# A decoder of two layers on eight cores: causal softmax by pairs of heads, experts' counts in PSUM, tempered products on VectorE

## The chip, the cores and the metric

One Trainium2 chip, all 8 cores. Every core runs the same program on its own 4 of the 32 sequences (the router's statistics need all 32, so layer 0 is computed for all of them on every core). The metric is the time of one execution on the slowest core, in microseconds, lower is better; the median of several runs stands for a kernel.

## What is computed

`x` is (32, 64, 128): 32 sequences of 64 tokens, width 128, 16 heads of 8. There are two layers, each with self attention, cross attention to a context and a feed-forward part, each on a layer norm of `x` and added to it:

```python
x = x + L0_attn(layernorm(x))                   # softmax(q k / sqrt 8) v
x = x + L0_xattn(layernorm(x), ctx, ctx)
x = x + L0_ffn(layernorm(x))                    # router, 8 experts, top 2, one shared
x = x + L1_attn(layernorm(x))                   # causal, "wide": keys and queries 128 wide per head
x = x + L1_xattn(layernorm(x), ctx, ctx)        # softmax with a learned temperature per head
x = x + L1_ffn(layernorm(x))                    # ternary weights, 8-bit activations, convolution
```

The three parts that the change touches:

```python
# L0_ffn: the mean weight of an expert over ALL tokens that chose it
cnt = m.sum(); wmean = (topw * m).sum() / maximum(cnt, 1)
out = out + where(sel[:, None], y * wmean, 0)
# L1_attn
y = einsum('bnd,hde->bhne', x, Wkqv) + bkqv     # k and q of 128, v of 8, per head
A = einsum('bhnd,bhmd->bhnm', q, k) / sqrt(128)
A = softmax(where(tril, A, -inf)); sa = einsum('bhnm,bhmd->bnhd', A, v); return sa @ Wp + bp
# L1_xattn
feats = [mean(scores), mean(max(scores)), mean(var(probs))]; log_t = clip(mlp(feats))
attn = softmax(qk / (2 * exp(log_t))); out = nan_to_num(attn) @ V
```

## The kernel before

The kernel is written with a hand-made order: five engine programs (TensorE `pe`, VectorE `dve`, ScalarE `act`, GpSimd `pool`, SyncE for the loads), and semaphores between them. Each engine runs its list in the written order, so a wait holds all that is behind it on that engine. `s.q.at(n)` in a wait means "n increments of q have been made in this stage".

Layer 0 runs over all 16 tiles of 128 tokens as a pipeline of 16 items (8 pairs of tiles, two attentions). Then each core goes on with its own two tiles (256 tokens, 4 sequences): the tail of the experts, the causal attention (`wide_*`), the tempered cross attention (`tempered_*`), the convolved feed-forward (`convolved_*`). PSUM is eight banks of 512 columns: psS[0], psS[1], psT[0], psT[1], psO, psV, psK, psQ. `keep_clock(pe, n)` issues n matmuls whose result nobody reads.

**Tail of the experts.** `pe_counts` (L987) sums the choices of all tokens per tile and expert into psK. `dve_tally` (L976 to L981) normalises the weights with its intermediates in psO; `pe_total` (L993) sums them. `dve_mean` reduces the counts (L1005), clamps them at 1 (L1006), takes the reciprocal (L1007), multiplies with the weights (L1013) and scales the down weights of the experts (L1019). `pe_down` (L1032) waits for that. GpSimd meanwhile multiplies the hidden activations with the masks of the chosen experts (`pool_masked`, L964). For the next attention, `maps_pe` (L531) computes the products of query and key weights of four heads at a time into `mapbank`: psS[1], psQ, psK, psS[0]; the one in psK waits until the counts have been read.

**Causal attention.** Keys are never formed: the query of a head is the projection of x by its map (L345, `pe_project`, two heads per pair n = 0..7, three slots psK, psQ, psT[1]), copied by ScalarE with a bias (`act_wide_queries`, L618), and the scores are that query times x transposed (L607; L675 for the last two pairs). A group g is four heads, two pairs. The scores of a group fill one of two banks, psS[g % 2]; each pair of the last group has a bank of its own. `pool_cmask` (L640) adds the causal mask and a bias per row (`rowterm`, L631) into one of two buffers. VectorE's `dve_wide_softmax` for a group of 512 columns: scores plus mask into `shifted` in SBUF (L651), maximum of each row (L653), subtraction (L655); `dve_last_softmax` does the same for the pairs of the last group, 256 columns each (L686, L688, L690). The exponential is ScalarE's (L415, L695). TensorE transposes the probabilities (L422, L703), ScalarE copies them to SBUF (L428, L709), TensorE multiplies them with the values (L452, L718) into psO, and VectorE divides by the row sums (L461, L467). `dve_values` (L378) lays out the values. `dve_context` lays out the values of the next stage's context (L756), sums the keys (L759), and forms constants for that stage (L760, L762, L841, L842), all in front of `dve_rowterm`.

**Tempered attention.** When the inverse temperature `over_t` is there (L885), `temper` (L821) multiplies the four groups of `shifted` with it: groups 0, 2 and 3 on VectorE, group 1 on GpSimd. Then exponentials (L415), transposes, copies (ScalarE L428 for groups 0 and 2, VectorE L434 for 1 and 3) and values follow.

Of the kernel before, what the change touches and what calls it, by code (L numbers as in the profile page):

```python
# [93 lines left out]
def build(nc, x_in, ctx_in, packs_in, out):  # L94

    at, width = offsets()
    with ExitStack() as ctx:
# [168 lines left out]
        counts = psK[:, TOK:TOK + TILES * E8]  # L266
        O = psO[:, 0:2 * H * VW].rearrange("p (a h v) -> p a h v", a=2, h=H)
# [168 lines left out]
        def pe_values(pe, a, g):  # L436
# [5 lines left out]
            if a is not E2:  # L442
                pe.wait_ge(s.pT.sem, s.pT.at(g + 1))
# [73 lines left out]
        def maps_pe(pe, banks):  # L517

            for k in banks:
# [75 lines left out]
        def pe_wide_scores(pe, a, g):  # L595

            s = a.s
            for n in (2 * g, 2 * g + 1):
# [35 lines left out]
        def pool_cmask(pool, a):  # L634
# [3 lines left out]
            for g in range(G):  # L638
                wait(pool, s.masked, g - 1)
# [3 lines left out]

        def dve_wide_softmax(dve, a, g):

            s = a.s
            sh = shifted[:, g, :].rearrange("p (r m) -> p r m", m=S)
            mx = rowmax[:, g, :, :].rearrange("p t h -> p (t h)")
            dve.wait_ge(s.scores.sem, s.scores.at(HG * g + HG))
            dve.wait_ge(s.cmask.sem, s.cmask.at(g + 1))  # L650
            nc.vector.tensor_tensor(shifted[:, g, :], psS[g % 2][:, :], cmask[:, g % 2, :], ALU.add).then_inc(s.masked.sem, 1)  # L651
            dve.wait_ge(s.masked.sem, s.masked.at(g + 1))
            nc.vector.tensor_reduce(mx, sh, AX.X, ALU.max).then_inc(s.rowmax.sem, 1)  # L653
            dve.wait_ge(s.rowmax.sem, s.rowmax.at(g + 1))
            nc.vector.tensor_tensor(sh, sh, bc(mx, 2, S), ALU.subtract).then_inc(s.shift.sem, 1)  # L655
# [3 lines left out]
        def half_of(t, j):  # L659

            return t.rearrange("p (t h m) -> p t h m", t=2, m=S)[:, :, 2 * j:2 * j + 2, :]

        def pe_last_scores(pe, a):

            s = a.s
            for j in range(2):
                n = 2 * LAST + j
                if j == 0:
                    pe_project(pe, a, n + 1)
                pe.wait_ge(s.q.sem, s.q.at(2 * n + 2))  # L670
                wait(pe, s.masked, LAST - 1 + j)
                for h in (2 * n, 2 * n + 1):
                    for b in range(PB):
                        o, c = 64 * (b % 2), (b // 2) * 256 + (h % HG) * S
                        last = nc.tensor.matmul(psS[1 - j][o:o + 64, c:c + S], qh[:, h % 4, b * S:(b + 1) * S],  # L675
# [3 lines left out]
        def dve_last_softmax(dve, a, j):  # L679

            s = a.s
            sh = half_of(shifted[:, LAST, :], j)
            mx = rowmax[:, LAST, :, 2 * j:2 * j + 2]
            dve.wait_ge(s.scores.sem, s.scores.at(HG * LAST + 2 * j + 2))
            dve.wait_ge(s.cmask.sem, s.cmask.at(G))
            nc.vector.tensor_tensor(sh, half_of(psS[1 - j][:, :], j), half_of(cmask[:, LAST % 2, :], j), ALU.add).then_inc(s.masked.sem, 1)  # L686
            dve.wait_ge(s.masked.sem, s.masked.at(G + j))
            nc.vector.tensor_reduce(mx, sh, AX.X, ALU.max).then_inc(s.rowmax.sem, 1)  # L688
            dve.wait_ge(s.rowmax.sem, s.rowmax.at(G + j))
# [1683 lines left out]
```

## Time and profile before

| | |
|---|---|
| median of 3 runs | 228.13 us (225.61 to 228.21) |
| the profiled execution | 228.39 us |
| its span on the slowest core | 226.6 us (cores 222.7 to 226.6) |
| TensorE busy | 210.6 us, 93% of the span |
| VectorE busy | 151.1 us, 67% |
| ScalarE busy | 132.8 us, 59% |
| GpSimd busy | 122.2 us, 54% |
| chain that ended last | TensorE 64%, VectorE 15%, GpSimd 6%, ScalarE 6% |

TensorE's busy time contains the fillers of `keep_clock`, and busy shares are means over stages with different limits. For a change in one stage the order of the instructions in that stage, and what each waits for, says more. A row of the timeline below gives the start in us from the span's start, the time from the start of the first to the end of the last of the instructions merged in the row, engine, line, operation, output and inputs, their shapes, and how many; in square brackets stand idle time in front and what ended it. Two rows of one engine can overlap by some 0.1 to 0.2 us, as the end of one instruction covers the start of the next.

### The profile page before, as it was taken

How to read it: one execution, taken by the hardware profiler on the slowest of the kernel's cores; microseconds unless marked ns; L12 is line 12 of the kernel's file. 1: busy time of each engine (PE TensorE's matmuls, PEld its weight loads, DVE VectorE, ACT ScalarE, POOL GpSimd, SP SyncE). 2: the span in 40 equal slices, each digit the busy share in tenths (PEclk: the TensorE clock that was granted, in tenths of full speed). 3: DMA queues.
4: the chain of work that ended last, by engine and by line, in shares of the span. 5: the costliest groups of instructions: out<-in, count | busy, mean ns of one | idle time of the engine just before them, and what ended most of it. 6: DMA issues, size and time to landing. Idle time of an engine off the chain costs nothing.

```text
span 226.6 us, 8299 instructions; the slowest of 8 cores (222.7 to 226.6 us)
## 1 busy us (share of the span) xinstructions
PE 210.6 (93%) x3468; PEld 150.0 (66%) x3468; DVE 151.1 (67%) x415; ACT 132.8 (59%) x259; POOL 122.2 (54%) x169
## 2 busy tenths in 40 slices
PE   8697989999999999999999999999999898888895
PEld 5454666666676777776777667598677666657653
DVE  4546744988888988868667737785788138754633
ACT  2545655777566887776567546475468227672052
POOL 8588876888888887996564110341740066320100
PEclk9999967999999999999999999999999999999999
DMA  4435354453342000000000000000000000000000
GB/s 94 166 135 166 118 171 105 141 160 104 90 147 61 4 3 3 3 4 3 3 3 6 3 3 3 0 3 0 3 3 3 3 0 0 3 0 3 0 0 23
DMA packets 3636, 9.86 MB, mean 43 GB/s; under 512 B 400, under 2 KB 1296, under 8 KB 3600
## 3 DMA queue, kind: packets, MB, share of 16 engines
q1 hardware_dynamic: 3600, 9.34, 13.7%
q8 instruction: 27, 0.44, 0.8%
q14 instruction: 9, 0.07, 0.1%
HBM read 9.21 MB, written 0.13 MB: 41 GB/s over the span
## 4 chain that ended last, share of the span: by engine, by line
PE 64%; DVE 15%; POOL 6%; ACT 6%; issue 5%; DMA 2%; SPq 0%; POOLq 0%; ACTq 0%; DVEq 0%
PE psO L1893 12%; PE psS L1829 8%; PE psT L1838 6%; PE psK L345 6%; PE psV L1816 3%; PE psS L345 3%; DMA x<-x_tiles 2%; PE psK L338 2%; PE psQ L345 2%; DVE maxes L1650 2%; PE psV L1921 2%; PE psO L452 2%; PE psK L1788 1%; POOL kx L2086 1%; PE psT L345 1%
## 5 line engine op out<-in xcount | busy, mean ns | idle before, releaser
L1650 DVE TENSOR_REDUCE maxes<-psS 128x16 f32<-128x1024 f32 x32 | 39.0, 1218 | 16.1 <-PE psS L1829 15.9
L1829 PE MATMUL psS<-kx,qT 32*64 32x256 f32 x512 | 35.6, 390 | 0.6 <-DVE maxes L1650 0.5
L2086 POOL TENSOR_TENSOR kx<-kT,w_A 128x1024 f32<-128x1024 f32 x15 | 28.4, 1893 | 14.2 <-ACT kT L2016 14.1
L1838 PE MATMUL psT<-qx,kT 32*64 32x256 f32 x512 | 34.3, 381 | 0.0
L2097 POOL TENSOR_TENSOR qx<-qT,w_A 128x1024 f32<-128x1024 f32 x16 | 30.3, 1893 | 2.5 <-PE psT L1838 2.5
L2024 ACT ACTIVATE shifted<-psT 128x1024 f32<-128x1024 f32 x16 | 16.4, 1022 | 14.0 <-PE psT L1838 14.0
L2024 ACT ACTIVATE probs<-psT 128x1024 f32<-128x1024 f32 x16 | 16.4, 1023 | 10.9 <-PE psT L1838 10.8
L1838 PEld LDWEIGHTS psT<-qx,kT 32*64 32x64 f32 x512 | 20.2, 134 | 3.4 <-issue 0.2
L1829 PEld LDWEIGHTS psS<-kx,qT 32*64 32x64 f32 x512 | 16.4, 132 | 7.2 <-issue 4.9
L1893 PEld LDWEIGHTS psO<-vbd,probs 128*64 128x64 f32 x512 | 17.0, 143 | 5.9 <-issue 5.9
L1601 ACT ACTIVATE xn<-x,in_shift,in_rstd 128x128 f32<-128x128 f32 x32 | 14.0, 485 | 9.8 <-POOL in_shift L1594 9.7
L1893 PEld LDWEIGHTS psO<-vbd,shifted 128*64 128x64 f32 x512 | 16.2, 138 | 5.2 <-issue 4.9
L1893 PE MATMUL psO<-vbd,probs 128*64 128x18 f32 x512 | 18.6, 216 | 0.0
L338 PE MATMUL psK<-ones 128*128 128x256 bf16 x124 | 16.1, 273 | 2.7 <-DVE esums L807 1.7
L1893 PE MATMUL psO<-vbd,shifted 128*64 128x18 f32 x512 | 17.8, 212 | 0.1
L318 POOL TENSOR_TENSOR rstd<-vareps,minus_half 128x2 f32<-128x2 f32 x3 | 2.1, 697 | 27.9 <-DVE vareps L312 27.9
L338 PE MATMUL psO<-ones 128*128 128x256 bf16 x91 | 14.5, 308 | 1.0 <-POOL plus_round L2175 1.0
L338 PEld LDWEIGHTS psK<-ones 128*128 128x128 bf16 x124 | 11.4, 99 | 5.2 <-DVE esums L807 2.2
L1846 PE MATMUL psT<-maxT,maxsel 32*64 32x512 bf16 x128 | 13.3, 403 | 0.6 <-ACT probs L2024 0.6
L2035 ACT ACTIVATE vbd<-psV 64x256 f32<-64x256 f32 x32 | 12.6, 395 | 2.0 <-PE psV L1816 1.6
L1670 DVE TENSOR_TENSOR maxT<-psQ,w_A 128x512 bf16<-128x512 bf16 x16 | 11.0, 685 | 3.4 <-PE psQ L1880 3.3
L1584 POOL TENSOR_SCALAR c_vareps<-c_mv 128x2 f32<-128x2 f32 x8 | 1.7, 214 | 21.3 <-DVE c_mv L1576 21.3
(357 smaller groups left out, 465.3 us busy)
## 6 DMA issues: line engine op xcount, KB each, us to landing
w_D<-weights_D SPq DMA_DIRECT2D x4, 477.5 KB, 3.6
w_F<-weights_F SPq DMA_DIRECT2D x3, 512.0 KB, 3.7
context<-ctx_T SPq DMA_DIRECT2D x2, 512.0 KB, 3.6
w_D<-weights_D SPq DMA_DIRECT2D x2, 477.0 KB, 4.5
w_C<-weights_C SPq DMA_DIRECT2D x2, 418.5 KB, 3.3
x<-x_tiles SPq DMA_DIRECT2D x1, 640.0 KB, 6.8
w_C<-weights_C SPq DMA_DIRECT2D x1, 419.0 KB, 3.3
x<-x_tiles SPq DMA_DIRECT2D x3, 128.0 KB, 5.4
```

The source lines that it names most:

```text
L338: nc.tensor.matmul(bank[:, 0:2 * P], halves[:, 0:P], halves, start=True, stop=True)
L345: last = nc.tensor.matmul(to[r, :], stationary[:, r], moving, start=start, stop=stop)
L1601: nc.scalar.activation(b.xn[:, a, :], src(a), ACT.Identity, bias=b.shift[:, a, :], scale=b.rstd[:, a, :]).then_inc(n.normed.sem, 1)
L1650: nc.vector.tensor_reduce(maxes[:, k % 2, 2 * half:2 * half + 2, 0:2 * HG], psSS[:, :].rearrange("p (g r m) -> p g r m", g=2, m=S), AX.X, ...
L1829: last = nc.tensor.matmul(psS[g % 2][o:o + 64, (b // 2) * 256:(b // 2) * 256 + 256], qT4[rows_of(g), k % 4, batch(b)], kx2[rows_of(g), k % ...
L1838: last = nc.tensor.matmul(psT[g % 2][64 * e:64 * e + 64, n * 256:n * 256 + 256], kT4[rows_of(g), k % 4, batch(b)], qx2[rows_of(g), k % 2, ...
L1846: nc.tensor.matmul(psT[g % 2][64 * e:64 * e + 64, :], maxsel[rows_of(g), e, :], maxT[rows_of(g), k % 2, :, :, :].rearrange("p n h q -> p ( ...
L1893: last = nc.tensor.matmul(psO[64 * n:64 * n + 64, head * 2 * VW:(head + 1) * 2 * VW], ring[:, g, n * 256 + h * S:n * 256 + h * S + S], vbd ...
L2024: nc.scalar.activation(probsTring[k % 2][:, 2 * half:2 * half + 2, :].rearrange("p g n -> p (g n)"), psTT[:, :], ACT.Exp, scale=DH ** -0.5 ...
L2035: nc.scalar.activation(vbd3[r, k % 3, :, :, e, 0:DH], psV[r, 0:2 * D].rearrange("p (t h d) -> p t h d", t=2, d=DH), ACT.Copy).then_inc(t.v ...
L2086: nc.gpsimd.tensor_tensor(kx2[:, k % 2, :, :], bc(kT4[:, k % 4, :], 1, HG), bc(w("headmask"), 2, TOK), ALU.mult).then_inc(t.kx.sem, 1)
L2097: nc.gpsimd.tensor_tensor(qx2[:, k % 2, :, :], bc(qT4[:, k % 4, :], 1, HG), bc(w("headmask"), 2, TOK), ALU.mult).then_inc(t.qx.sem, 1)
```

## The change

- `dve_mean`: the sum of the counts and its clamp are written to columns of psK behind the counts (`chosen_sum`) instead of to `total` in SBUF; the reciprocal reads them there. The map in psK therefore waits for 8 steps of the route instead of 6.
- Causal softmax: all eight pairs go one by one through `dve_pair_softmax`, with three banks in turn (psS[0], psS[1], psO). The sum with the mask is written back to the scores' bank; maximum and subtraction read PSUM, and only the shifted scores go to SBUF. Scores of pair n wait for the subtraction of pair n - 3.
- ScalarE copies the queries of pairs 4 to 7 without an exponential between them; the exponentials of groups 1 and 2 follow. TensorE transposes group 0 ahead of the last pair's scores; four fillers go, the other three move ahead of the first values. The copy of group 2's transposes moves to VectorE. The constants of the context move behind it.
- The four products with the temperature are all on VectorE.

```diff
+        chosen_sum = psK[:, TOK + TILES * E8:TOK + TILES * E8 + E8]
@@ act_exp
-            if a is not E2 or g == 0:
-                act.wait_ge(a.s.shift.sem, a.s.shift.at(g + 1))
-            elif g == 1:
-                act.wait_ge(a.s.shift_1.sem, a.s.shift_1.at(1))
-            else:
-                act.wait_ge(a.s.shift.sem, a.s.shift.at(g))
+            act.wait_ge(a.s.shift.sem, a.s.shift.at(2 * g + 2 if a is causal else g + 1))
@@ maps_pe
-                    pe.wait_ge(c.route.sem, c.route.at(6))
+                    pe.wait_ge(c.route.sem, c.route.at(8))
@@ pe_wide_scores
-                if n == 2 * g:
-                    wait(pe, s.masked, g - 1)
+                wait(pe, s.shift, n - 2)
...
-                        last = nc.tensor.matmul(psS[g % 2][o:o + 64, c:c + S], qh[:, h % 4, b * S:(b + 1) * S],
+                        last = nc.tensor.matmul(score_bank(n)[o:o + 64, c:c + S], qh[:, h % 4, b * S:(b + 1) * S],
@@ pool_cmask
-                wait(pool, s.masked, g - 1)
+                wait(pool, s.masked, 2 * (g - 1))
@@
+        def score_bank(n):
+
+            return (psS[0], psS[1], psO)[n % 3]
@@ pe_last_scores
+                else:
+                    pe_transpose(pe, a, 0)
                 pe.wait_ge(s.q.sem, s.q.at(2 * n + 2))
-                wait(pe, s.masked, LAST - 1 + j)
+                wait(pe, s.shift, n - 2)
@@ in place of dve_wide_softmax and dve_last_softmax
+        def dve_pair_softmax(dve, a, n):
+
+            s = a.s
+            g, j = n // 2, n % 2
+            scores = half_of(score_bank(n)[:, :], j)
+            mx = rowmax[:, g, :, 2 * j:2 * j + 2]
+            dve.wait_ge(s.scores.sem, s.scores.at(2 * n + 2))
+            dve.wait_ge(s.cmask.sem, s.cmask.at(g + 1))
+            nc.vector.tensor_tensor(scores, scores, half_of(cmask[:, g % 2, :], j), ALU.add).then_inc(s.masked.sem, 1)
+            dve.wait_ge(s.masked.sem, s.masked.at(n + 1))
+            nc.vector.tensor_reduce(mx, scores, AX.X, ALU.max).then_inc(s.rowmax.sem, 1)
+            dve.wait_ge(s.rowmax.sem, s.rowmax.at(n + 1))
+            nc.vector.tensor_tensor(half_of(shifted[:, g, :], j), scores, bc(mx, 3, S), ALU.subtract).then_inc(s.shift.sem, 1)
@@ dve_context: what follows the sum of the keys is a function of its own
+        def dve_context_constants(dve):
+
             nc.vector.tensor_scalar(querybias[:], w("groupmask"), w("E_bq"), None, ALU.mult).then_inc(e.querybias.sem, 1)
@@ dve_mean
-            then(nc.vector.tensor_reduce(total[:], counts.rearrange("p (t e) -> p e t", e=E8), AX.X, ALU.add))
-            then(nc.vector.tensor_scalar(total[:], total[:], 1.0, None, ALU.max))
-            then(nc.vector.reciprocal(total[:], total[:]))
+            then(nc.vector.tensor_reduce(chosen_sum, counts.rearrange("p (t e) -> p e t", e=E8), AX.X, ALU.add))
+            then(nc.vector.tensor_scalar(chosen_sum, chosen_sum, 1.0, None, ALU.max))
+            then(nc.vector.reciprocal(total[:], chosen_sum))
@@ wide_pe
-            for g in (0, 1):
-                pe_transpose(pe, a, g)
-            keep_clock(pe, 4, psV)
+            pe_transpose(pe, a, 1)
             pe_transpose(pe, a, 2)
+            keep_clock(pe, 3, psV)
             for g in (0, 1):
                 pe_values(pe, a, g)
-            keep_clock(pe, 3, psV)
             pe_last_transpose(pe, a, 0)
@@ wide_act
-            act_wide_queries(act, a, (4, 5))
-            act_exp(act, a, 1)
-            act_wide_queries(act, a, (6, 7))
-            act_exp(act, a, 2)
+            act_wide_queries(act, a, range(4, 8))
+            for g in (1, 2):
+                act_exp(act, a, g)
             for g in (0, 1):
                 act_probsT(act, a, g)
-            act_last_exp(act, a, 0)
-            act_probsT(act, a, 2)
-            act_last_exp(act, a, 1)
+            for j in range(2):
+                act_last_exp(act, a, j)
@@ wide_dve
-            dve_wide_softmax(dve, a, 0)
-            dve_values(dve, a)
-            for g in range(1, LAST):
-                dve_wide_softmax(dve, a, g)
-            for j in range(2):
-                dve_last_softmax(dve, a, j)
+            for n in range(2 * G):
+                dve_pair_softmax(dve, a, n)
+                if n == 1:
+                    dve_values(dve, a)
+            dve_probsT(dve, a, 2)
+            dve_context_constants(dve)
@@ tempered_dve
             for g in range(G):
-                if g != 1:
-                    temper(dve, nc.vector, g, E2.s.shift)
+                temper(dve, g)
@@ gpsimd program
-            temper(pool, nc.gpsimd, 1, E2.s.shift_1)
```

## Rows read from the trace of the kernel before

**Rows 1.** Cores: span from first to last instruction, mean granted TensorE clock.

```profile
core 1: 226.6 us, clock 0.985
core 2: 222.7 us, clock 1.000
```

**Rows 2.** Chain that ended last, 170 to 179 us: start, length, engine, output, line.

```profile
170.80 1.56 ACT qh L618 x4
...
173.09 1.02 PE psT L422 x8
174.11 0.44 PE psV L338 x4
...
177.26 0.38 PE psT L703 x2
...
178.10 0.44 PE psO L718 x8
```

**Rows 3.** Timeline of all engines, tail of the experts, 151.2 to 154 us.

```profile
149.97 2.50 POOL L964 TENSOR_TENSOR hidden<-probs,hidden 128x512 f32<-128x512 f32 x2 [3.88 <-ACT probs L955]
...
151.53 0.96 DVE L1006 TENSOR_SCALAR total<-total 128x8 f32<-128x8 f32 x1
...
151.90 0.29 PE L993 MATMUL psO<-tally,ones 128*128 128x8 f32 x2
...
152.04 1.14 PE L531 MATMUL psK<-w_D 128*128 128x128 f32 x8
...
152.53 0.20 DVE L1007 RECIPROCAL total<-total 128x8 f32<-128x8 f32 x1
152.77 0.34 DVE L1013 TENSOR_TENSOR expertmean<-total,psO 64x4 f32<-64x4 f32 x2
...
153.58 0.68 PE L1032 MATMUL psV<-w_C,hidden 128*128 128x128 f32 x4 [0.40 <-DVE w_C L1019]
```

**Rows 4.** Timeline of VectorE, its steps with PSUM operands just before.

```profile
149.91 0.18 DVE L978 TENSOR_SCALAR psO<-psO 128x16 f32<-128x16 f32 x1
150.12 0.26 DVE L979 RECIPROCAL tok<-psO 128x16 f32<-128x16 f32 x1
```

**Rows 5.** Timeline of all engines, causal attention, 160 to 175 us.

```profile
160.26 1.53 DVE L760 TENSOR_SCALAR querybias<-w_A,w_E 128x4 f32<-128x4 f32 x1
...
161.21 0.62 PE L625 MATMUL psT<-biasmaps,xT 128*128 128x16 f32 x4
...
162.67 0.64 PE L607 MATMUL psS<-xT,qh 128*64 128x64 f32 x16
162.81 2.04 POOL L640 TENSOR_TENSOR cmask<-w_D,rowterm 128x512 f32<-128x512 f32 x2 [1.05 <-DVE rowterm L631]
...
164.69 0.69 DVE L651 TENSOR_TENSOR shifted<-psS,cmask 128x512 f32<-128x512 f32 x1 [1.96 <-PE psS L607]
...
166.97 0.87 DVE L378 TENSOR_TENSOR vbd<-psV,w_D 64x256 f32<-64x256 f32 x2
...
170.34 1.03 PE L345 MATMUL psQ<-xT,maps 128*64 128x256 f32 x8
...
172.61 0.42 DVE L686 TENSOR_TENSOR shifted<-psS,cmask 128x256 f32<-128x256 f32 x1
...
173.52 0.43 DVE L690 TENSOR_TENSOR shifted<-shifted,rowmax 128x256 f32<-128x256 f32 x1
...
173.86 0.42 DVE L686 TENSOR_TENSOR shifted<-psS,cmask 128x256 f32<-128x256 f32 x1
```

**Rows 6.** Timeline of all engines, products with the temperature, 200 to 202 us.

```profile
200.56 2.74 DVE L821 TENSOR_TENSOR tempered<-shifted,over_t 128x512 f32<-128x512 f32 x3 [0.95 <-ACT over_t L885]
200.60 1.55 POOL L821 TENSOR_TENSOR tempered<-shifted,over_t 128x512 f32<-128x512 f32 x1 [5.88 <-ACT over_t L885]
201.28 0.63 ACT L415 ACTIVATE tempered<-tempered 128x512 f32<-128x512 f32 x1 [0.83 <-DVE tempered L821]
...
202.18 1.18 ACT L415 ACTIVATE tempered<-tempered 128x512 f32<-128x512 f32 x2 [0.27 <-POOL tempered L821]
```

More of the change, by code:

```diff
@@ L441, in pe_values @@
                 pe.wait_ge(ready.sem, ready.at(2))
-            if a is not E2:
-                pe.wait_ge(s.pT.sem, s.pT.at(g + 1))
+            if a is causal:
+                ready = s.pT_odd if g == 2 else s.pT
+                pe.wait_ge(ready.sem, ready.at(1 if g == 2 else g + 1))
             elif g % 2 == 0:
@@ L642, in pool_cmask @@
                                         bc(rowterm[:, :, HG * g:HG * g + HG], 3, S), ALU.add).then_inc(s.cmask.sem, 1)
[L644 to L655, printed above, removed]
         LAST = G - 1
@@ L674, in pe_last_scores @@
                         o, c = 64 * (b % 2), (b // 2) * 256 + (h % HG) * S
-                        last = nc.tensor.matmul(psS[1 - j][o:o + 64, c:c + S], qh[:, h % 4, b * S:(b + 1) * S],
+                        last = nc.tensor.matmul(score_bank(n)[o:o + 64, c:c + S], qh[:, h % 4, b * S:(b + 1) * S],
                                                 xT[:, b * S:(b + 1) * S], start=True, stop=True)
                     last.then_inc(s.scores.sem, 1)
-        def dve_last_softmax(dve, a, j):
+        def dve_pair_softmax(dve, a, n):
             s = a.s
[L682 to L689, printed above, removed]
-            nc.vector.tensor_tensor(sh, sh, bc(mx, 3, S), ALU.subtract).then_inc(s.shift.sem, 1)
+            g, j = n // 2, n % 2
[8 more added lines that the diff above has]
+            nc.vector.tensor_tensor(half_of(shifted[:, g, :], j), scores, bc(mx, 3, S), ALU.subtract).then_inc(s.shift.sem, 1)
         def act_last_exp(act, a, j):
-            act.wait_ge(a.s.shift.sem, a.s.shift.at(G + j))
+            act.wait_ge(a.s.shift.sem, a.s.shift.at(2 * LAST + j + 1))
             nc.scalar.activation(half_of(a.probs[:, LAST, :], j), half_of(a.exponents[:, LAST, :], j), ACT.Exp,
@@ L712, in pe_last_values @@
         def pe_last_values(pe, a, j):
-            pe.wait_ge(a.s.pT.sem, a.s.pT.at(G + j))
+            pe.wait_ge(a.s.pT.sem, a.s.pT.at(LAST + j))
             hp = 2 * LAST + j
@@ L815, in act_keep, with temper @@
                                  rowmax[:].rearrange("p g t h -> p t g h"), ACT.Copy).then_inc(e.kept.sem, 1)
-        def temper(engine, instructions, g, done):
-            engine.wait_ge(E1.s.shift.sem, E1.s.shift.at(g + 1))
-            engine.wait_ge(e.over_t.sem, e.over_t.at(1))
-            instructions.tensor_tensor(tempered[:, g, :].rearrange("p (t h m) -> p t h m", t=2, m=S),
+        def temper(dve, g):
+            dve.wait_ge(e.over_t.sem, e.over_t.at(1))
+            nc.vector.tensor_tensor(tempered[:, g, :].rearrange("p (t h m) -> p t h m", t=2, m=S),
                                        shifted[:, g, :].rearrange("p (t h m) -> p t h m", t=2, m=S),
-                                       bc(over_t[:, :, HG * g:HG * g + HG], 3, S), ALU.mult).then_inc(done.sem, 1)
+                                       bc(over_t[:, :, HG * g:HG * g + HG], 3, S), ALU.mult).then_inc(E2.s.shift.sem, 1)
         def dve_variance(dve):
@@ L2126, in build @@
             "pack": "D", "scale": D ** -0.5, "exponents": shifted, "probs": probs, "n": norm_signals(),
-            "s": signals(f"xT:1 q_ps:{H // 2} q:{H} scores:{H} row_ps:1 row:1 cmask:{G} masked:{G + 1} rowmax:{G + 1} shift:{G + 1} exp:{G + 1} "
-                         f"v_ps:1 v:2 pT:{G + 1} " + weighing), "tbank": (psT[0], psT[1], psK, psQ)})
+            "s": signals(f"xT:1 q_ps:{H // 2} q:{H} scores:{H} row_ps:1 row:1 cmask:{G} masked:{2 * G} rowmax:{2 * G} shift:{2 * G} exp:{G + 1} "
+                         f"v_ps:1 v:2 pT:{G} pT_odd:1 " + weighing), "tbank": (psT[0], psT[1], psK, psQ)})
         E1 = named({
```

2 lines of the change are left out of this document (1 added, 1 removed).

## Prediction

> **What bounds the kernel now.** I read the spans of the cores first [rows 1]. Core 1 sets the time with 226.6 us; core 2 runs the same program in 222.7 us at a full granted clock. The profiled execution took 228.39 us, so 1.8 us lie around the span, and the median of the runs is 228.13 us, 0.26 us less. Next I followed the chain of work that ended last, in order of time [rows 2], to see which engine sets the end in each of the three places that the diff touches. In the tail of the experts it passes through VectorE's mean and ends on TensorE, which stands idle for 0.40 us before the down projection [rows 3]. In the causal attention it goes through VectorE's softmax only at the start; towards the end it is ScalarE's copies of the queries, then TensorE's own list of transposes, fillers and values [rows 2]. In the products with the temperature it passes from ScalarE through GpSimd [rows 6]. The rest of the span (the sixteen pipelined items of layer 0, up to 140 us, and the last feed-forward) has no instruction that the diff changes.
>
> **Experts' counts.** `dve_mean` clamps eight counts in 0.96 us (L1006), although the same kind of instruction on a PSUM tile of twice the width takes 0.18 us (L978) [rows 3, 4]. The reason stands in the row of GpSimd: its two products L964 start at 149.97 and last 2.50 us together, to 152.47; L1006 ends at 152.49. The clamp, SBUF to SBUF, waits for GpSimd; L978 and L979 ran at 149.91 and 150.12, beside the first of those products, and did not wait, having PSUM operands. In the new kernel the sum, the clamp and the input of the reciprocal are in psK. Clamp 151.53 to 151.71, reciprocal (0.26, L979) from 151.74 to 152.00. Then `dve_mean` waits for the weights' total of L993, which ends at 151.90 + 0.29 = 152.19, so the product L1013 starts at about 152.23 instead of 152.77. TensorE's down projection followed L1013 by 153.58 - 152.77 = 0.81 us; now it could start at 153.04.
>
> The cost is a later fence: `maps_pe` may overwrite psK only after eight steps of the route instead of six, that is after the reciprocal at 152.00 and not after the sum at 151.50. The maps L531 in psK started at 152.04, so with the signal's way (0.05 to 0.1) they start at about 152.1. Queued behind them on TensorE is the down projection. L531 lasts 1.14 to its modelled end, 0.14 of which or so overlaps what follows (a start at 153.0 to 153.24). I take the down projection at 153.13: **-0.45**. From both sides: -0.54 if nothing else binds, and +0.25 if the clamp stays at 0.96, because then the fence opens at 152.75 (clamp to 152.49, reciprocal 0.26) and L531 slips by 0.75 with only 0.40 of idle time and 0.1 of tail to absorb it.
>
> **Start of the causal softmax.** Until now group 0 (four heads) starts at 164.69, behind the scores of its second pair [rows 5]. Pair 0's scores end at 162.67 + 0.64 = 163.31. The mask for it needs `rowterm`, which stood on VectorE behind the context constants, among them L760, of the clamp's kind and 1.53 us long for four elements a row. These constants move behind the softmax: TensorE's row products end at 161.21 + 0.62 = 161.83, so `rowterm` (0.2, as L978) is there at about 162.1, and the first mask (half of 2.04, 1.02), which it released at 162.81, is done at about 163.2 instead of 163.83. So pair 0 starts at about 163.4, bound by its scores, 1.3 us earlier. The moved constants cost L760's short form (0.2, as L978), and about 1 us with their others, in the gap of VectorE between the last shift and the reciprocal that waits for the values. GpSimd is idle there, so L760 has no reason to be 1.53 long; if it were, the constants would end 1.3 us later than I put them, which is about when the reciprocal wants VectorE.
>
> **Length of the softmax.** One pair costs, by the last two pairs of the old kernel, 173.86 - 172.61 = 1.25 us from start to start (0.42 each, with the waits between) [rows 5]. Eight pairs take 10.0 us, plus 0.1 for the last end, and `dve_values` 0.9 (L378, 0.87) [rows 5]: from 163.4 to 174.4. The old one ended at 173.86 + 1.25 + 0.1 = 175.2. So splitting four groups in eight pairs costs more instructions (24 against 15) but starts earlier, has no idle time, and its two-input instructions no longer read two SBUF tiles beside GpSimd. From pair 1 on, VectorE is the slower of the two (pair 1's scores end at 164.6, just when it wants them), and TensorE is never held by the three banks: pair 6 needs pair 3's shift, done at 169.4, and its scores start past 171.
>
> The masked scores are now written to and read from PSUM. The rows of this shape show no extra cost: L686, PSUM source, 0.42; L690, SBUF source, 0.43 [rows 5]. But of two small reciprocals the one with a PSUM source is dearer (L979, 0.26; L1007, 0.20) [rows 3, 4]. I take 0, by the same shape, and 0.06 for each of the 16 instructions that change their source as the other end: 0.96 us, a rival below. The Trainium skill ("VectorE: DVE Perf Modes", section "The TRN2 errata — SBUF-src ops pay a fixed extra latency per instruction") gives a fixed part of 120 cycles for a PSUM source against 58 for an SBUF source; by it, an estimate, the softmax would end 1.0 us later than by the rows of its own shape, at 175.4.
>
> **End of the causal stage.** What counts is TensorE's list. ScalarE no longer stands in front of pair 6 and 7's queries with the exponential of group 1: TensorE's projection 7 starts at 170.34 and ends at 171.37, and the two pairs' four copies (1.56 in the chain [rows 2]) can be over at 172.2 instead of 172.36. Its exponentials of groups 1 and 2 come behind them: group 1 at 172.2 to 172.8 (0.63, L415 [rows 6]). That is a new wait: the transpose of group 1 waits for it, until 172.86. Old order: both transposes, four fillers (0.44), third transpose, values and so on from 173.02 or so to the last transpose at 177.26, 4.17 us after 173.09 [rows 2]. Of that list the fillers (0.44) and group 0's transpose (half of 1.02, 0.51), which moves ahead of pair 7's scores into the wait for the query copy, go: 3.22 us are left. 172.86 + 3.22 = 176.1 for the last transpose instead of 177.26. The last values followed it by 178.10 - 177.26 = 0.84, a round trip through ScalarE, which stays. Against -1.15 I set 0.15 for the third transpose, which waits for the second exponential behind the first: **-1.0**. Under this list VectorE has to hand over three things: the shift of pair 7 at 174.4, so that both half exponentials (0.42 each) are over at 175.1 and wanted only at 176.1; the copy of group 2's transposes, now its own (0.69, the form of 512 elements), from 174.4 to 175.1, wanted at about 175.6; and the constants, over at 176.3, ahead of a reciprocal wanted at 177.4. The tightest leaves 0.5 us. ScalarE loses that copy. Bounds: -1.15 with no wait for the exponentials, and -0.5 if VectorE's instructions are 0.06 dearer (below).
>
> **Products with the temperature.** VectorE's second product L821 starts beside GpSimd's and stops until GpSimd is done; the three take 2.74 from 200.56 on, the GpSimd one 1.55 from 200.60 [rows 6]. ScalarE's exponential of group 1 waits for GpSimd until 202.15. With four on VectorE, spaced like 0.6 (0.69 long alone), the second is done at 201.9. ScalarE is then just over with group 0 (201.28 + 0.63 = 201.91), so group 1's starts at 201.94 instead of 202.18: **-0.24**, and each later one is fed at 0.6 us, its own length. Bounds: 0 if something behind it binds; 0.24 is itself nearly the most, since ScalarE has no gap left between the exponentials.
>
> **Sum.** 0.45 + 1.0 + 0.24 = 1.7 us: 228.39 - 1.7 = 226.7 for the profiled execution, and 226.4 against the median (0.26 less). The parts follow each other on the chain with joins between (norms, projections) that no edit touches, so I add them.
>
> **Rivals.**
> - VectorE bounds the causal stage. For it: it has no idle time from 163.4 to 174.4, and any extra on its instructions passes straight to the copy of group 2. Against: 0.5 us of slack and equal rows. With 0.06 more (L979 against L1007) on 16 instructions, 0.96 us, 0.46 go to the end: 227.2 for the profiled execution. By the Trainium skill's figure (same page and section) it would be 0.54, an estimate.
> - The fence on psK takes the place of the clamp, the 0.96 not being GpSimd's doing: +0.25 instead of -0.45, so 227.4. Against: L1006 ends 0.02 us after GpSimd's product, and L978, beside the product in front, took 0.18.
> - Slower than before: the granted clock falls in the causal stage, as four fillers go and TensorE twice waits for ScalarE in front of transposes. Core 1's mean clock of 0.985 against 1.000 stands beside 3.9 us of span [rows 1]. One such fall there gives 226.4 + 3.9 = 230.3 against the median. It decides from the moment that it takes over 1.7 us. Against: TensorE's list has less idle time than before up to that place.
> - The edits don't do what they say (all is on other engines' slack): 228.1. Against: the chain passes through each place.
> - The fall of clock that core 1 has now does not come in the slowest core: the lowest run of before, 225.61, less 1.7, is 223.9.
>
> **How the numbers follow.** The forecast (226.0 to 226.9) has 0.5; VectorE bound 0.14, the fence 0.06, no effect 0.08 (against the median 226.9, 227.1 and 228.1), the slower clock 0.05, the undisturbed clock 0.17. The range runs from 223.9 to 228.3. A change of 2% is about what a measurement of this kernel can tell: 4.6 us, below 223.6 or over 232.7. Faster 0.05 (part of the last case), slower 0.02, the same 0.93.
>
> **What would show it.** L1006 at about 0.2 and the down projection 0.4 to 0.5 earlier behind the sum; the first masked pair 0.7 us after the first scores' start, no idle time on VectorE until pair 7, 0.42 for each of its 24 instructions; the last values 1.0 us nearer to the first scores; no product on GpSimd and exponentials of the tempered groups back to back. Wrong it would be if the masked instructions took over 0.48, if TensorE waited for `pT_odd`, or if a new low clock stood between 158 and 182 us.

## The result and the profile after

The changed kernel takes 226.39 us (median of 19 runs); the kernel before takes 228.17 us in the same series. The ratio is 0.9931 with a 95% interval of 0.9903 to 0.996: 0.4 to 1.0% faster, so within the 2% that count here as no change. The ratio is taken over the fast executions alone, as in a few a whole die ran slower, and so it is not quite the quotient of the two medians. The forecast was 226.4 us. The profiled execution took 224.11 us; what differs most between executions is the granted clock in layer 0 (0.98 up to 141 us on core 1 before, and 1.00 behind), so the cores whose clock was 1.000 compare better: 222.7 to 223.9 us before (three cores, the fastest of them in [rows 1]), 220.8 to 222.3 us after (four cores).

Cores of the changed kernel: span from the first to the last instruction, mean granted TensorE clock.

```profile
core 4: 221.7 us, clock 0.991
core 5: 220.8 us, clock 1.000
core 6: 222.3 us, clock 1.000
```

A gain of 1.8 us is hard to see in times that spread by some 3. The stretches behind layer 0 repeat to within some 0.02 us from core to core and from execution to execution wherever the granted clock stays at 1.00 in them. Three stretches cover the edits, and all experiments are read by them, each on the slowest core of its profiled execution, where the clock is 1.00 in all three:

- experts: from the tally's first step (L976, after: L968) to the residual (L1040, after: L1032);
- causal: from the first projection by a map (L345, after: L346) to the residual (L513, after: L510);
- tempered: from the first product (L821, after: L813) to the residual.

| kernel | experts | causal | tempered |
|---|---|---|---|
| before | 6.94 | 21.03 | 9.49 |
| changed | 6.46 | 20.06 | 9.25 |
| difference | -0.48 | -0.97 | -0.24 |
| forecast | -0.45 | -1.0 | -0.24 |

The three sum to -1.69 us, where the medians differ by 228.17 - 226.39 = 1.78.

One core of the changed kernel is an exception. On core 4 the granted clock falls to 0.50, the lower of its two levels (1.2 instead of 2.4 GHz), near the end of the causal stage. Core 4 of the changed kernel by windows: window, its length, busy time of TensorE, of its weight loads, of VectorE, ScalarE and GpSimd, each with the number of instructions, granted clock, DMA share and GB/s.

```profile
157.00:173.00 16.00, 15.87 (x287) 12.79 (x287) 12.16 (x32) 10.64 (x25) 4.50 (x5) 1.00 0.02 4
173.50:176.50 3.00, 2.95 (x14) 2.12 (x13) 0.56 (x3) 0.38 (x1) 0.00 (x0) 0.50 0.00 0
```

Its causal stretch is 176.75 - 155.82 = 20.93 us, 0.87 more than on the slowest core. TensorE had been busy for 15.87 of the 16 us in front of the fall. Core 5 was as busy in the same window and kept its clock, so what brings the fall is not shown. Core 4 did not set the time, as core 6 was slower (222.3 us).

Tail of the experts after, timeline of VectorE and then, in a second view, of TensorE (start, length, engine, line, operation, output and inputs, shapes, count; idle time in front).

```profile
149.05 0.17 DVE L998 TENSOR_SCALAR psK<-psK 128x8 f32<-128x8 f32 x1
149.26 0.21 DVE L999 RECIPROCAL total<-psK 128x8 f32<-128x8 f32 x1
149.81 0.34 DVE L1005 TENSOR_TENSOR expertmean<-total,psO 64x4 f32<-64x4 f32 x2 [0.34 <-PE psO L985]
```

```profile
149.41 0.29 PE L985 MATMUL psO<-tally,ones 128*128 128x8 f32 x2
149.62 1.13 PE L528 MATMUL psK<-w_D 128*128 128x128 f32 x8
150.62 2.56 PE L1024 MATMUL psV<-w_C,hidden 128*128 128x128 f32 x20
```

The clamp takes 0.17 us where it took 0.96 [rows 3]. VectorE now has 0.34 us of idle time before L1005, and that is not GpSimd's but TensorE's doing: it waits for the total of the weights, L985. The down projection follows L1005 by 0.81 us, as before, and there is no idle time left on TensorE in front of it. The maps in psK start 149.62 - 146.75 = 2.87 us after the tally's first step, in the kernel before 152.04 - 149.24 = 2.80. The later fence holds them by 0.07 us, and the down projection does not feel it (experiment 3).

Causal attention after, timeline of VectorE: the first pair, a later one, and what follows the last.

```profile
160.39 0.43 DVE L676 TENSOR_TENSOR psS<-psS,cmask 128x256 f32<-128x256 f32 x1 [1.29 <-PE psS L603]
...
163.89 0.43 DVE L676 TENSOR_TENSOR psO<-psO,cmask 128x256 f32<-128x256 f32 x1
...
164.81 0.42 DVE L680 TENSOR_TENSOR shifted<-psO,rowmax 128x256 f32<-128x256 f32 x1
165.16 0.42 DVE L676 TENSOR_TENSOR psS<-psS,cmask 128x256 f32<-128x256 f32 x1
...
171.10 0.42 DVE L680 TENSOR_TENSOR shifted<-psS,rowmax 128x256 f32<-128x256 f32 x1
171.44 0.68 DVE L430 COPY context<-psK 128x512 f32<-128x512 f32 x1
172.04 0.22 DVE L753 TENSOR_SCALAR querybias<-w_A,w_E 128x4 f32<-128x4 f32 x1
```

The softmax begins 160.39 - 157.24 = 3.15 us after the first projection (forecast 163.4 - 160.2 = 3.2), has no gap, needs 165.16 - 163.89 = 1.27 us per pair, and ends at 171.52, 14.28 us after the projection (forecast 14.2). The instructions with a PSUM source last 0.42 to 0.43, as L690 with an SBUF source did [rows 5]. L753, 1.53 us long before [rows 5], takes 0.22 now that GpSimd is idle.

The same stage on TensorE, timeline from the last projection on.

```profile
167.29 1.04 PE L346 MATMUL psQ<-xT,maps 128*64 128x256 f32 x8
168.16 0.64 PE L664 MATMUL psS<-xT,qh 128*64 128x64 f32 x16
168.72 0.66 PE L418 MATMUL psT<-w_A,probs 128*128 128x128 f32 x4
169.31 0.69 PE L664 MATMUL psS<-xT,qh 128*64 128x64 f32 x16
169.93 0.66 PE L418 MATMUL psT<-w_A,probs 128*128 128x128 f32 x4
170.42 0.60 PE L418 MATMUL psK<-w_A,probs 128*128 128x128 f32 x4
170.85 0.49 PE L339 MATMUL psV<-ones 128*128 128x256 bf16 x3
171.28 1.11 PE L449 MATMUL psO<-vbd,context 128*64 128x18 f32 x32
172.32 0.44 PE L693 MATMUL psQ<-w_A,probs 128*128 128x128 f32 x2
172.69 0.65 PE L449 MATMUL psO<-vbd,context 128*64 128x18 f32 x16
173.26 0.44 PE L693 MATMUL psT<-w_A,probs 128*128 128x128 f32 x2
173.63 0.96 PE L708 MATMUL psO<-vbd,context 128*64 128x18 f32 x16
```

No row has idle time in front. The last transpose starts 173.26 - 157.24 = 16.02 us after the first projection, before 16.99.

Products with the temperature after, timeline of all engines.

```profile
196.56 2.50 DVE L813 TENSOR_TENSOR tempered<-shifted,over_t 128x512 f32<-128x512 f32 x4 [0.88 <-ACT over_t L877]
197.29 1.83 ACT L411 ACTIVATE tempered<-tempered 128x512 f32<-128x512 f32 x3 [0.76 <-DVE tempered L813]
```

Four products on VectorE take 2.50 us, where three took 2.74 beside GpSimd's one [rows 6], and ScalarE's first three exponentials run without a gap.

### The profile page after: what moved, and what is told of

It is laid out like the page before. It is cut to its first block, busy times and chain, and to the rows that moved or that the text cites. A ratio compares the mean times of both kernels' runs of the same rounds, so it can differ in the third digit from the quotient of the medians.

```text
span 222.3 us, 8301 instructions; the slowest of 8 cores (220.8 to 222.3 us)
## 1 busy us (share of the span) xinstructions
PE 206.3 (93%) x3464; PEld 148.2 (67%) x3464; DVE 147.7 (66%) x426; ACT 132.2 (59%) x258; POOL 120.7 (54%) x168
## 4 chain that ended last, share of the span: by engine, by line
PE 72%; DVE 10%; ACT 5%; POOL 5%; issue 4%; DMA 3%; SPq 0%; POOLq 0%; ACTq 0%; DVEq 0%
PE psO L1880 13%; PE psS L1816 8%; PE psK L346 7%; PE psT L1825 6%; PE psV L1803 3%; PE psS L346 3%; PE psQ L346 3%; DMA x<-x_tiles 3%; PE psK L339 2%; PE psK L1775 2%; PE psV L1908 2%; PE psT L346 2%; PE psO L449 2%; POOL kx L2073 1%; DVE shifted L404 1%
## 5 line engine op out<-in xcount | busy, mean ns | idle before, releaser
L1825 PE MATMUL psT<-qx,kT 32*64 32x256 f32 x512 | 33.6, 375 | 0.0
L1880 PEld LDWEIGHTS psO<-vbd,probs 128*64 128x64 f32 x512 | 16.2, 138 | 5.5 <-issue 5.5
L1880 PE MATMUL psO<-vbd,probs 128*64 128x18 f32 x512 | 17.8, 212 | 0.0
L339 PE MATMUL psO<-ones 128*128 128x256 bf16 x91 | 13.8, 298 | 1.0 <-POOL plus_round L2162 1.0
```

The source lines that it names most:

```text
L339: nc.tensor.matmul(bank[:, 0:2 * P], halves[:, 0:P], halves, start=True, stop=True)
L1825: last = nc.tensor.matmul(psT[g % 2][64 * e:64 * e + 64, n * 256:n * 256 + 256], kT4[rows_of(g), k % 4, batch(b)], qx2[rows_of(g), k % 2, ...
L1880: last = nc.tensor.matmul(psO[64 * n:64 * n + 64, head * 2 * VW:(head + 1) * 2 * VW], ring[:, g, n * 256 + h * S:n * 256 + h * S + S], vbd ...
```

## Experiments

Each is one profiled execution on the eight cores; the kernels of the last two were also timed. Line numbers differ a little from kernel to kernel.

**1. The counts in PSUM alone**, on the kernel before: the diff's edit of `dve_mean` with `c.route.at(8)`.

> The kernel before with the experts' counts in PSUM and the later fence, nothing else. The stretch from the first step of the tally to the residual of the feed-forward (149.24 to 156.18 = 6.94 us before, 6.46 after). Theory (the clamp waited for GpSimd, the fence costs little): the clamp takes 0.17 us, the stretch 6.46. Rival (part of the 0.48 comes from elsewhere in the change): over 6.6. The causal stretch (first projection by a map to the residual) stays at 21.03 and the tempered one (first product to the residual) at 9.49 by both.

Measured: 6.45, 21.02 and 9.49 us, the clamp 0.17. The edit has its gain by itself.

**2. The later fence alone.**

```diff
-                    pe.wait_ge(c.route.sem, c.route.at(6))
+                    pe.wait_ge(c.route.sem, c.route.at(8))
```

> The kernel before with only the later fence: the sum and the clamp stay in SBUF, and the maps in psK wait for the reciprocal. Theory of the prediction (the fence would have cost 0.25 us, had the clamp stayed slow): the clamp stays at 0.96, the maps in psK start 0.75 us later, the stretch from the tally to the residual is 6.94 + 0.2 to 0.25 = 7.15 to 7.2 us. Rival (the fence costs nothing, TensorE's idle time takes it): 6.94.

Timeline of all engines, tail of the experts, of this kernel.

```profile
151.56 0.97 DVE L1006 TENSOR_SCALAR total<-total 128x8 f32<-128x8 f32 x1
...
152.91 1.13 PE L531 MATMUL psK<-w_D 128*128 128x128 f32 x8 [0.70 <-DVE total L1007]
```

```profile
153.88 2.40 PE L1032 MATMUL psV<-w_C,hidden 128*128 128x128 f32 x20
```

The stretch is 7.04: the fence alone costs 0.10 us, neither 0 nor the 0.2 to 0.25 that were expected. The second view (TensorE alone) shows why. From the tally's first step (149.27 here, 149.24 before) the down projection starts 4.61 us later against 4.34, so the 0.27 are there at its start. But it takes 2.40 instead of 2.56 us. That it runs faster when it starts later fits with its waits: each of its chunks waits for one of the four scalings L1019, which take 0.88 us together, and their first starts 153.88 - 153.18 = 0.70 us ahead of it, where it started 0.43 us ahead before (at 153.15). That it is these waits was not tried by itself.

**3. GpSimd's products cut short**, on the kernel before; the clamp stays in SBUF.

```diff
-                own = hidden[:, 2 * k:2 * k + 2, :]
-                nc.gpsimd.tensor_tensor(own, masks[:, 2 * k:2 * k + 2, :], own, ALU.mult)
+                own = hidden[:, 2 * k:2 * k + 2, 0:2]
+                nc.gpsimd.tensor_tensor(own, masks[:, 2 * k:2 * k + 2, 0:2], own, ALU.mult)
```

> The kernel before, in which GpSimd multiplies only the first two tokens of each row of hidden activations with the masks (the experts' outputs of the others are left unmasked). Theory (the clamp waits for GpSimd's product): the clamp takes 0.17 to 0.2 us although it still reads and writes SBUF, and the stretch from the tally to the residual is 6.4 to 6.5 us. Rival (the clamp is slow by itself in SBUF): 0.96 and 6.94.

Timeline of all engines, of this kernel, 149 to 154.5 us.

```profile
150.38 0.20 POOL L964 TENSOR_TENSOR hidden<-probs,hidden 128x4 f32<-128x4 f32 x1 [0.28 <-ACT probs L955]
...
151.45 0.17 DVE L1006 TENSOR_SCALAR total<-total 128x8 f32<-128x8 f32 x1
...
151.96 1.14 PE L531 MATMUL psK<-w_D 128*128 128x128 f32 x8
...
153.02 1.66 PE L1032 MATMUL psV<-w_C,hidden 128*128 128x128 f32 x12
```

The same clamp on the same SBUF tile takes 0.17 us once GpSimd has finished, and the stretch is 6.46. The 0.79 us were a wait for GpSimd. The kernel also tells what the later fence costs, as it has the earlier one: its maps in psK start 151.96 - 149.16 = 2.80 us after the tally's first step, not 2.87, and its down projection starts at 3.86, where the changed kernel's starts at 150.62 - 146.75 = 3.87.

**4. The products with the temperature alone**, on the kernel before: the diff's edits of `temper`, `act_exp` for the tempered stage, `tempered_dve` and GpSimd's program.

> The kernel before with the four products with the temperature on VectorE, nothing else. Theory: the stretch from the first product to the residual goes from 9.49 to 9.25 us, each product takes 0.69 us; the other two stretches stay at 6.94 and 21.03. Rival (the 0.24 needed the rest of the change): over 9.4.

Measured: 9.24; the others 6.92 and 21.03.

**5. TensorE's old order in the changed kernel.**

```diff
@@ pe_last_scores
-                else:
-                    pe_transpose(pe, a, 0)
@@ wide_pe
+            pe_transpose(pe, a, 0)
             pe_transpose(pe, a, 1)
+            keep_clock(pe, 4, psV)
             pe_transpose(pe, a, 2)
-            keep_clock(pe, 3, psV)
             for g in (0, 1):
                 pe_values(pe, a, g)
+            keep_clock(pe, 3, psV)
```

> The changed kernel with TensorE's old order at the end of the causal stage: group 0's transpose behind the last scores again, four fillers more, the three others behind the values. Theory (TensorE's own list sets the end): the last transpose comes 0.85 us later (0.5 for the transpose, 0.4 for the fillers), the causal stretch goes from 20.06 to 20.9 us. Rival (VectorE's earlier end or ScalarE's order brought the gain): under 20.4.

Measured: 20.85, the last transpose at 16.81: 0.79 us of the 0.97 are lost. Timeline of TensorE: without the transpose in between, the last pair's scores wait 0.47 us for their query.

```profile
171.67 0.69 PE L662 MATMUL psS<-xT,qh 128*64 128x64 f32 x16 [0.47 <-ACT qh L614]
```

**6. TensorE's new order alone**, on the kernel before, with the softmax by groups and ScalarE's old order: the reverse of 5.

> The kernel before with TensorE's new order alone at the end of the causal stage (group 0's transpose ahead of the last pair's scores, four fillers gone, three moved); the softmax by groups, the two banks and ScalarE's order stay. Theory (most of the gain is TensorE's list): the causal stretch goes from 21.03 to 20.3 us. Rival (without the earlier softmax, VectorE's and ScalarE's late half exponentials hold the new list): over 20.6.

Measured: 20.68. The order alone brings 0.35 us, neither the 0.7 of the theory nor quite nothing. Timeline of all engines, ScalarE's and TensorE's rows.

```profile
168.97 0.63 ACT L415 ACTIVATE probs<-shifted 128x512 f32<-128x512 f32 x1 [0.74 <-DVE shifted L655]
...
169.50 0.82 ACT L618 ACTIVATE qh<-psK,biasmaps 128x256 f32<-128x256 f32 x2
...
170.38 0.69 PE L677 MATMUL psS<-xT,qh 128*64 128x64 f32 x16 [0.30 <-ACT qh L618]
...
170.99 0.66 PE L422 MATMUL psT<-w_A,probs 128*128 128x128 f32 x4
...
171.58 0.69 PE L677 MATMUL psS<-xT,qh 128*64 128x64 f32 x16
```

ScalarE stands 0.74 us before the exponential of group 1, whose shift VectorE has not finished, and query 6 stands behind it. Pair 6's scores start 170.38 - 158.90 = 11.48 us after the first projection; in the changed kernel they start at 168.16 - 157.24 = 10.92. By the time they are done, query 7 is ready too (its copies follow those of query 6 at once), so the transpose that moved ahead of pair 7 covers no wait and only changes places; what is left of the new order are the four fillers. Experiments 5 and 6 together: 0.79 lost by undoing the order, 0.35 won by it alone, and 0.18 by everything else alone. The two halves need each other: 0.44 us come only when query 6 is early and a transpose is there to use the wait that then arises.

**7. ScalarE's old order in the changed kernel** (exponential of group 1 between the queries of pairs 5 and 6, that of group 2 behind pair 7).

> The changed kernel with ScalarE's old order: exponential of group 1 between the queries of pairs 5 and 6, that of group 2 behind pair 7. Theory: by now the shift of pair 3 is done early enough (166.50) that the exponential is over before projection 6 wants copying, so the edit is worth nothing: 20.06 plus or minus 0.05. Rival (the exponential in front of the copies held TensorE, as the prediction says of ScalarE): 20.3 or more.

Measured: 20.07. Timeline of ScalarE.

```profile
168.60 0.84 ACT L614 ACTIVATE qh<-psT,biasmaps 128x256 f32<-128x256 f32 x2 [0.49 <-PE psT L346]
169.41 0.63 ACT L411 ACTIVATE probs<-shifted 128x512 f32<-128x512 f32 x1
169.95 0.82 ACT L614 ACTIVATE qh<-psK,biasmaps 128x256 f32<-128x256 f32 x2
```

The exponential has no idle time before it now: it fits between two queries. With the earlier softmax ScalarE's new order is worth nothing. On core 2 of this execution the granted clock fell to 0.50 at the same place as on core 4 of the changed kernel, and its stretch is 20.83.

**8. The context's constants in front of the row term again.**

```diff
             dve_context(dve)
+            dve_context_constants(dve)
             dve_rowterm(dve, a)
@@
             dve_probsT(dve, a, 2)
-            dve_context_constants(dve)
```

> The changed kernel with the context's constants in front of the row term again. Theory (VectorE has some 0.55 us of slack under TensorE's list): the first pair starts 0.5 to 0.6 us later, every pair with it, and the causal stretch grows by at most 0.1, to 20.1 or 20.15. Rival (VectorE's chain sets the end): the 0.5 arrive in full, 20.6.

Timeline of VectorE.

```profile
160.63 1.53 DVE L753 TENSOR_SCALAR querybias<-w_A,w_E 128x4 f32<-128x4 f32 x1
...
164.32 0.43 DVE L676 TENSOR_TENSOR psS<-psS,cmask 128x256 f32<-128x256 f32 x1 [1.22 <-POOL cmask L636]
```

The first pair starts 3.75 us after the projection instead of 3.15, bound by the mask. From the second pair on it is 0.54 us late (165.59 - 160.57 = 5.02 against 161.72 - 157.24 = 4.48), and the stretch is 20.08: all but 0.02 is absorbed. Of the 1.3 us by which the softmax starts earlier, 0.5 are slack.

**9. VectorE delayed** by three additions in front of pair 5.

```diff
             for n in range(2 * G):
+                if n == 5:
+                    dve.wait_ge(a.s.shift.sem, a.s.shift.at(n))
+                    for k in range(3):
+                        nc.vector.tensor_tensor(half_of(tempered[:, k, :], 0), half_of(shifted[:, 0, :], 0),
+                                                bc(rowmax[:, 0, :, 0:2], 3, S), ALU.add)
                 dve_pair_softmax(dve, a, n)
```

> The changed kernel with three additions of 256 elements a row into a scratch tile on VectorE, in front of pair 5 (1.1 us together with their wait). Theory (0.55 of slack, then VectorE's copy of group 2's transposes holds TensorE): the causal stretch grows by 0.5 to 0.6, to 20.6. Rivals: VectorE sets the end now (20.06 + 1.1 = 21.2), or it has a slack of over 1 us (20.06).

Measured: 20.69, that is 0.63 of the 1.1 us, so VectorE has 0.5 us of slack. TensorE stops at two places. The first is not the one expected.

```profile
173.12 0.66 PE L418 MATMUL psK<-w_A,probs 128*128 128x128 f32 x4 [0.28 <-ACT probs L411]
```

ScalarE waits for pair 5's shift, and TensorE's transpose of group 2 behind it: this transpose comes 173.12 - 172.18 = 0.94 us behind the one of group 1, in the changed kernel 0.49, so it is 0.45 us late. But the wait that ends last is the second, the one expected. Chain that ended last, of this kernel:

```profile
174.91 0.61 DVE context L430
...
175.56 0.65 PE psO L449 x16
```

The values of group 2 (L449) start when VectorE's copy of that group's transposes is over. They start 175.56 - 159.49 = 16.07 us after the first projection, in the changed kernel 172.69 - 157.24 = 15.45: 0.62 of the 0.63 us. The copy follows VectorE's last shift at once and is 1.14 us late, whatever the transposes do, so it alone would give them. By these rows the copy has 1.14 - 0.62 = 0.52 us of slack, and pair 5's shift 1.14 - 0.45 = 0.69.

**10. Without the three fillers** (`keep_clock(pe, 3, psV)` in front of the values goes).

> The changed kernel without the three fillers that stand in front of the first values. Theory (TensorE's list sets the end, and VectorE has 0.5 us of slack): the causal stretch shrinks by the fillers' 0.35 us, from 20.06 to 19.7. Rivals: the copies that the values wait for hold TensorE anyway (20.06), or the granted clock falls behind the gap and the stretch is over 20.1.

Measured: 19.74. TensorE's list was the bound, to the length of the fillers (0.32 of 0.35). The rival with the clock came on one core, core 5: it fell to 0.50, and the stretch there is 20.54.

**11. In addition the last transpose ahead of group 2's values.**

```diff
             pe_last_transpose(pe, a, 0)
-            pe_values(pe, a, 2)
             pe_last_transpose(pe, a, 1)
+            pe_values(pe, a, 2)
```

> As the one without the three fillers, and with the last transpose ahead of group 2's values, so that ScalarE's last copy runs beside them. Theory: the last transpose of pair 7 is wanted at once when its exponential is over, and the round trip through ScalarE is covered: another 0.4 to 0.5 us, the causal stretch at 19.2 to 19.3, the ratio to the kernel before 0.989 or so. Rival (VectorE's last shift sets the end by then): 19.5 or more.

Measured: 19.18; ratio to the kernel before 0.9892 (0.9849 to 0.9935). Timeline of TensorE.

```profile
174.67 0.38 PE L693 MATMUL psT<-w_A,probs 128*128 128x128 f32 x2
174.98 0.65 PE L449 MATMUL psO<-vbd,context 128*64 128x18 f32 x16
175.47 0.63 PE L708 MATMUL psO<-vbd,context 128*64 128x18 f32 x16
```

The last values take 0.63 us instead of 0.96: they no longer stop for ScalarE's copy in their middle. The granted clock is 1.00 from 156 to 180 us on all eight cores, without any of the seven fillers that the kernel before had here; in experiment 10, also without them, one core's fell.

**12. In addition another order in the tail of the experts**: the total of the weights ahead of the second bank of maps, the third bank behind the down projection.

```diff
+            pe_total(pe)
             maps_pe(pe, (1,))
-            pe_total(pe)
-            maps_pe(pe, (2,))
             pe_down(pe, 0)
             pe_down(pe, 1)
+            maps_pe(pe, (2,))
             pe_context(pe)
@@ experts_act
-            maps_act(act, (1, 2))
+            maps_act(act, (1,))
             nc.scalar.activation(warm[:], minus_round[:], ACT.Exp)
+            maps_act(act, (2,))
@@ wide_pe
-            keep_clock(pe, 6, psO)
+            keep_clock(pe, 2, psO)
```

> In addition the tail of the experts in another order: the total of the weights ahead of the second bank of maps, the third bank of maps behind the down projection, four of six fillers gone. Theory (the down projection waits for the mean, and that for the total, which stands behind maps on TensorE): the stretch from the tally to the residual goes from 6.46 to 6.15 us, the ratio to 0.988. Rival (the third maps, now behind, reach into the norm's stretch and hold the transposes of the tokens): the time from the residual to the first projection grows from 4.03 us by as much.

Measured: 6.15, 19.17 and 9.25; from the residual (155.99) to the first projection (160.01) 4.02 us, so nothing is given back. Ratio to the kernel before 0.9899 (0.9859 to 0.9939); its interval overlaps that of experiment 11, and in time the two can't be told apart. By the stretches it is 1.2 us ahead of the changed kernel (0.31 + 0.89), and its fastest core takes 219.7 us where the changed kernel's takes 220.8.

## Why the prediction came out

**Experts' counts, -0.45; measured -0.48.** The clamp's wait for GpSimd is shown by experiment 3, not only argued from two ends that agree. The size came out by a step that was half wrong. The prediction had two bounds for the down projection, 153.04 behind the total of the weights (L993) and the product L1013, and 153.13 behind the maps in psK, and took the later. In the time of the kernel before it starts at 149.24 + 3.87 = 153.11. The maps did slip by the 0.06 that was allowed (0.07), but experiment 3, where they do not, has the down projection no earlier, so the other bound holds it: L1013 starts at 149.24 + 149.81 - 146.75 = 152.30 instead of 152.23. The two lay 0.09 us apart, which is why the number does not show it. The bound on the other side was mis-sized: "+0.25 if the clamp stays at 0.96" holds for the start of the down projection (0.27), but its end comes only 0.10 us later, as it then runs 0.16 us faster. I had taken its length of 2.56 us for fixed.

**Start and length of the softmax.** Start, pitch and end fall within 0.1 us of the forecast. The other end, 0.06 us more for an instruction with a PSUM source, did not come: 0.42 to 0.43 in PSUM, and the small reciprocal of eight columns takes 0.21 from PSUM and 0.20 from SBUF [rows 3]. The comparison of L979 with L1007 misled as they differ in width and layout too. The Trainium skill's larger fixed part for PSUM sources ("VectorE: DVE Perf Modes", "The TRN2 errata — SBUF-src ops pay a fixed extra latency per instruction") is not seen in these rows, and the measurement decides.

**End of the causal stage, -1.0; measured -0.97.** That TensorE's list sets the end is shown by experiments 5, 10 and 11. The sum is right, but two things in its reading were not. The waits that it gave to the transposes did not come: that of group 1 was to wait for the exponential and that of group 2 for the next one (0.15 us), and both start without idle time, the first behind the scores of pair 7, at 169.93 - 157.24 = 12.69 us, where 172.86 - 160.20 = 12.66 was forecast by way of ScalarE. That these agree is luck. From there to the last transpose it took 173.26 - 169.93 = 3.33 us, where the sum had 3.22 and 0.15. The other was wrong by what it left out: group 0's transpose was booked as moved "into the wait for the query copy" in the same way as the fillers as gone. In the kernel before there is next to no such wait at pair 7, because pair 6 waited already. It exists only once query 6 is early, and experiment 6 (0.35 instead of 0.7) shows how much hangs on that. The text put the reason for the early query in ScalarE's new order. Experiment 7 takes that away and loses nothing: pairs whose shifts are done earlier are enough. Whether ScalarE's new order with the old softmax by groups would also be enough was not tried; experiment 8, in which the softmax is late by 0.5 and next to nothing is lost, does not tell, as both edits stand in it. Nor was it tried which part of the new softmax the rest hangs on: the pairs, the three banks, or the sum written back to PSUM.

**Slack of VectorE, 0.5.** Right in size and in place: in experiment 9 the copy of group 2's transposes is what ends last, with 0.52 of slack. What the prediction did not have is the place next to it, pair 5's shift by way of the exponential and the transpose of group 2, with 0.69.

**Products with the temperature, -0.24; measured -0.24** (experiment 4, alone).

**The rivals.** VectorE as the bound is ruled out by 8 and 9, the fence in place of the clamp by 3 and the rows of the tail. The fall of the granted clock in the causal stage, one of the prediction's signs of being wrong, did come, but on core 4 alone. It cost that core 0.87 us, where the rival put 3.9 on it from the span of a core whose clock had fallen elsewhere, and it did not set the time. In the profiled executions of the eight kernels with the softmax by pairs such a fall stands on 6 of 64 cores (one each in the changed kernel and in experiments 7, 8 and 10, two in experiment 9), in those of the six with the softmax by groups on none of 48. None of the six was the slowest core. This is too little to say that the change or the missing fillers bring it, and too little to rule it out. The case of an undisturbed clock is what the slowest core of the profiled execution was (224.11 for the execution, where 223.9 had been worked out), and that is the lowest of the 19.

## What to carry to other kernels

A change of 0.8% can't be read from a time that spreads by 1.5%, but it can from stretches between two named instructions, which here repeated to 0.02 us wherever an edit did not touch them and the clock stayed up. Look at more than the slowest core, though: a fall of the clock on another one shows in no median. Before crediting a rewrite of the arithmetic, undo the order of the queues that came with it: of 0.97 us in the causal stage 0.79 hung on where one transpose and the fillers stood, though the order could use this only with the earlier softmax, and two of the edits (ScalarE's order and the constants' place) were worth nothing given the others. And where a VectorE instruction of a few elements lasts 0.96 us instead of 0.17 and ends with a GpSimd instruction beside it, try, as here, its operands in PSUM.

## What the hardware showed

A VectorE instruction held back by GpSimd ended sooner after its release than it lasts alone. In experiment 6, timeline of all engines:

```profile
167.34 1.04 POOL L640 TENSOR_TENSOR cmask<-w_D,rowterm 128x512 f32<-128x512 f32 x1 [2.14 <-DVE shifted L651]
...
168.02 0.91 DVE L655 TENSOR_TENSOR shifted<-shifted,rowmax 128x512 f32<-128x512 f32 x1
...
170.71 0.69 DVE L655 TENSOR_TENSOR shifted<-shifted,rowmax 128x512 f32<-128x512 f32 x1
```

L655 reads two SBUF tiles. Beside GpSimd's mask, which ends at 168.38, it ends at 168.93, 0.55 us later; alone it lasts 0.69, so that some 0.14 us of its own time lay before the release. The softmax by groups loses 0.91 - 0.69 = 0.22 us to this at each of two groups, and the pairs, which read PSUM and a row of maxima, lose none. In the tempered stage GpSimd may have waited in its turn: its product, which started 0.04 us behind VectorE's, took 1.55 us [rows 6], where its mask of the same size takes 1.04. No run tried this one.
